# A two-layer recurrent block: value product and output product regrouped, sums in column groups, work of VectorE, ScalarE and GpSimd re-placed

**Trace summary.** One profiled execution on the slowest core, in us unless ns is written; L12 is line 12 of the kernel. 1 busy time (PEld: TensorE's weight loads), 2 busy tenths in 40 slices (PEclk: granted clock), 3 DMA queues, 4 the chain that ended last, 5 costly groups with the idle time before them and its releaser, 6 DMA issues. The chain is left out here.

```text
span 615.4 us, 17249 instructions
## 1 busy us (share of the span) xinstructions
PE 559.5 (91%) x6186; PEld 457.8 (74%) x6186; DVE 497.1 (81%) x1459; ACT 400.8 (65%) x842; POOL 347.3 (56%) x362
## 2 busy tenths in 40 slices
PE   3879999999989999999989999999999999899591
PEld 3458967788678877888678877788777886688571
DVE  5867398987889788996989778896989868697757
ACT  5626767666947768468766769378685678538252
POOL 4845156852597446962668425963569625664214
PEclk9869999999999999999999999999999999999887
DMA  8064014412143032521244130630334311450101
GB/s 253 3 200 113 2 35 138 108 36 70 36 164 114 0 103 40 166 74 31 73 140 122 19 100 13 163 107 12 92 98 128 55 35 35 140 140 1 35 0 35
DMA packets 47488, 49.68 MB, mean 81 GB/s; under 512 B 5952, under 2 KB 30528, under 8 KB 47296
## 3 DMA queue, kind: packets, MB, share of 16 engines
q1 hardware_dynamic: 47424, 48.75, 27.9%
HBM read 44.27 MB, written 4.46 MB: 79 GB/s over the span
## 5 line engine op out<-in xcount | busy, mean ns | idle before, releaser
L696 ACT ACTIVATE act_sq<-u 128x512 f32<-128x512 f32 x128 | 76.1, 624 | 106.9 <-DVE u L957 80.1
L492 PEld LDWEIGHTS bank_y<-late,act_sq 128*128 128x128 f32 x1024 | 124.7, 194 | 13.9 <-ACT act_sq L696 9.4
L492 PE MATMUL bank_y<-late,act_sq 128*128 128x128 f32 x1024 | 127.7, 278 | 3.6 <-ACT act_sq L696 3.6
L1299 POOL TENSOR_TENSOR kF<-kF,tot 128x256 f32<-128x256 f32 x96 | 89.0, 948 | 55.1 <-PE bank_c L469 28.9
L948 DVE TENSOR_TENSOR rF<-rF,tot 128x512 f32<-128x512 f32 x96 | 89.9, 977 | 13.5 <-PE bank_c L469 8.6
L957 DVE SCALAR_TENSOR_TENSOR u<-bank_h,cw_b 128x512 f32<-128x512 f32 x128 | 82.7, 681 | 19.9 <-ACT act_sq L696 13.2
L1269 POOL TENSOR_TENSOR rs<-ve,minus_half 128x4 f32<-128x4 f32 x32 | 34.8, 1088 | 58.0 <-DVE ve L916 57.8
L483 PE MATMUL bank_h<-xnT_hi,w_hi 128*128 128x512 f32 x128 | 58.8, 459 | 8.2 <-DVE u L957 3.7
L1370 POOL TENSOR_TENSOR o_out<-att,x 128x512 f32<-128x512 f32 x15 | 19.5, 1301 | 67.3 <-DVE att L1146 67.3
L484 PE MATMUL bank_h<-xnT_hi,w_lo 128*128 128x512 f32 x128 | 51.5, 402 | 0.0
L485 PE MATMUL bank_h<-xnT_lo,w_hi 128*128 128x512 f32 x128 | 51.4, 402 | 0.0
(11 more groups left out here) (176 smaller groups left out, 1348.4 us busy)
## 6 DMA issues: line engine op xcount, KB each, us to landing
cw_b<-cw_rows SPq DMA_DIRECT2D x128, 256.0 KB, 4.5
x_in<-x SPq DMA_DIRECT2D x16, 256.0 KB, 3.2
x_res<-x SPq DMA_DIRECT2D x16, 256.0 KB, 3.2
out<-o_out SPq DMA_DIRECT2D x16, 256.0 KB, 2.2
late<-in_late SPq DMA_DIRECT2D x1, 1024.0 KB, 8.8
cw_rows<-rootT SPq DMA_DIRECT2D x64, 4.0 KB, 1.4
vw<-in_w SPq DMA_DIRECT2D x1, 512.0 KB, 7.2
early<-in_early SPq DMA_DIRECT2D x1, 483.5 KB, 6.4
```

The costliest lines, as they stand in the source:

```text
L492: last = mm(at("moe", g)[:, j * P:(j + 1) * P], act_sq[g][:, j * P:(j + 1) * P], w2[:, e, :], start=(e == 0 and j == 0), stop=(e == E - 1) ...
L696: af(act_sq[g][:], u[g][:], ACT.Square).then_inc(done["act_sq"][g], 1)
L1299: tt(left, left, pairs(g, l)[:, :, 1:2].to_broadcast([P, G // (2 * half), half]), ALU.mult).then_inc(done["kF_level"][g], 1)
```

**Timings so far.**

- time, median of 3: 616.67 us (616.64 to 617.83)
- profiled execution: 617.2 us, span 615.4 us
- busy: PE, DVE, ACT, POOL: 91%, 81%, 65%, 56% of the span
- PE weight loads: 74%
- granted PE clock, mean: 0.974
- DMA share of 16 engines, main queue: 27.9%

**Computes.**

```python
# layer 0, xn = layernorm(x)
w = sigmoid(xn @ Wx @ Ww + bw); k = xn @ Wk; v = xn @ Wv; r = sigmoid(xn @ Wr)
state = (1 - w)[..., None] * state + k[..., None] * v[..., None, :]   # per token and head
out = einsum('bhd,bhde->bhe', r, state)
s = outs @ Wo
g = silu(moe(xn)); x = x + s * g
# layer 1, xn = layernorm(x)
q, k = relu(xn @ Wq.T + bq), relu(xn @ Wk.T + bk); v = xn @ Wv.T + bv
kv = einsum('bnhd,bnhp->bhdp', k, v); k_sum = k.sum(axis=1)
denom = maximum(einsum('bnhd,bhd->bnh', q, k_sum), 1e-6)[..., None]
out = einsum('bnhd,bhdp->bnhp', q, kv) / denom
s = layernorm(out + xn) * gamma + beta
g = silu(sigmoid(xr @ W_r.T) * (relu(xk @ W_k.T) ** 2 @ W_v.T)); x = x + s * g
```

**Change tried.**

- Values are the plain `v` (128 wide per token) instead of `vw` (256 wide). `mix` now takes the values as stationary operand and the scores as moving one, each head into its own 64 output rows, giving the transposed `yT`; ACT drains it, and a new product `mixed` multiplies it with `Wo`. The transposes of the next front stand between the mixes and these products.
- `kv_sums` runs as four products of 32 stationary columns and 72 moving ones in place of one of 128 by 129. A column of ones sits behind each head's 8 values; `kvm` becomes one DVE operation, and contexts are read head by head.
- The statistics of the input of the turn after next move on DVE from the tail to steps 5 and 6 of the main part; their power on POOL moves to the end of the main part. The loads of `x_in` move with them.
- The last multiplication of layer 1 (with `gate1`) moves from DVE to POOL, except in the last turn.
- ACT: `front_hi` and both value drains come before layer 1's rows, each lane's `ffn_k` drain before that lane's `front_r`, squares behind. POOL's r products wait for lane 1's `xn1`. PE: `front_values` before `tail_turned`.

```diff
 def mix(i, g):
-    writable(pe, i, g, "y")
+    writable(pe, i, g, "yT")
     drained(pe, i, g, "level7")
     for j in range(TILES):
-        o = at("y", g)[:, j * P:(j + 1) * P]
-        parts = [(a_diag[g][:, j, h, :], vw[g][:, j, h * P:(h + 1) * P]) for h in range(NH)]
-        if j % CH:
-            parts += [(a_off[g][:, j // CH, h, :], vw[g][:, j - 1, h * P:(h + 1) * P])
-                      for h in range(NH)]
-        for n, (s, v) in enumerate(parts):
-            last = mm(o, s, v, start=(n == 0), stop=(n == len(parts) - 1))
-    fills(last, g, "y")
+        for h in range(NH):
+            e = slice(h * HS, (h + 1) * HS)
+            last = mm(at("yT", g)[e, j * P:(j + 1) * P], v0[g][:, j, e], a_diag[g][:, j, h, :],
+                      start=True, stop=(j % CH == 0), skip_group_check=True)
+        for h in range(NH if j % CH else 0):
+            e = slice(h * HS, (h + 1) * HS)
+            last = mm(at("yT", g)[e, j * P:(j + 1) * P], v0[g][:, j - 1, e],
+                      a_off[g][:, j // CH, h, :], start=False, stop=True, skip_group_check=True)
+    fills(last, g, "yT")
+
+def mixed(i, g):
+    drained(pe, i, g, "yT")
+    token_product(i, g, "y", yT[g], WT["Wo"][:], range(TILES), P)

 # kv_sums
-            last = mm(at(name, g)[:, s * 256:s * 256 + P + 1], k_tok[g][:, j, :],
-                      v_tok[g][:, j, :], start=(c == 0), stop=(c == CH - 1))
+            for b in range(P // BLK):
+                rows = slice(b * BLK, (b + 1) * BLK)
+                last = mm(at(name, g)[rows, s * 256:s * 256 + HG * DEN], k_tok[g][:, j, rows],
+                          v_tok[g][:, j, b * HG:(b + 1) * HG, :], start=(c == 0), stop=(c == CH - 1),
+                          skip_group_check=True)

 # front_values (PE)
-        for m, name in enumerate(("vw_lo", "vw_hi")):
-            token_product(i, g, name, znT[g], w_vo[:], (2 * m, 2 * m + 1), NH * P)
+        token_product(i, g, "v", znT[g], WT["Wv0"][:], range(TILES), P)

 # end of PE's main
-    if next_front:
-        front_turned(i + 1)
     for g in both:
         mix(i, g)
+    for g in both:
+        if next_front:
+            front_turned(i + 1, g)
+        mixed(i, g)

 # PE turn
     front_products(i + 1)
+    front_values(i + 1)
     tail_turned(i)
-    front_values(i + 1)

 # ACT turn
     main(i, True, last_out)
+    mixed(i)
     front_first(i + 1)
+    for g in both:
+        front_values(i + 1, g)
     tail_rows(i)
     for g in both:
         tail_shift(i, g)
-    front_values(i + 1, 0)
     tail_q(i)
-    front_values(i + 1, 1)
     for g in both:
         tail_kv(i, g)
-    front_r(i + 1)
-    front_hi(i + 1)
+    for g in both:
+        tail_key(i, g)
+        front_r(i + 1, (g,))
     for g in both:
         tail_ffn(i, g)

 # DVE main, steps 5 and 6
+    if next_front and more and n == STATS_AT[g]:
+        (front_moments if g else front_sums)(i + 2, both, stats_step)
 # DVE turn
-    if more:
-        front_stats(i + 2, both, front_step)

 # POOL turn
     main(i, last_out)
+    if more:
+        front_rstd(i + 2, both)
     tail_gate(i)
+    ready(pool, i, LANES - 1, "xn1")
     front_rk(i + 1)
     front_r(i + 1)
     front_root(i + 1)
     front_lo(i + 1)
-    if more:
-        front_rstd(i + 2, both)
 # POOL add_residual
+    if not gated:
+        ready(pool, i, g, "gate1")
+        tt(o_out[g][:], s2[g][:], gate1[g][:], ALU.mult).then_inc(done["gated"][g], 1)
+        ready(pool, i, g, "gated")
+        o = o_out[g]
+    tt(o_out[g][:], o[:], x1[g][:], ALU.add).then_inc(done["out"][g], 1)
```

More of the change, by code:

```diff
@@ L51 @@
 AH, AD = 16, 8
+HG = BLK // AD
+DEN = AD + 1
 EPS = 1e-5
@@ L56 @@
 FILLS = {
-    "c0": ["xnT", "route", "decay", "r", "vw_hi", "level0", "level2", "level4", "level6"],
-    "c1": ["znT", "k", "vw_lo", "diag", "level1", "level3", "level5", "level7"],
-    "h": [f"h{e}" for e in range(E)] + ["y", "q", "kv_hi", "ffn_r", "ffn_v", "ctx_hi"],
+    "c0": ["xnT", "route", "decay", "r", "level0", "level2", "level4", "level6"],
+    "c1": ["znT", "k", "v", "diag", "level1", "level3", "level5", "level7"],
+    "h": [f"h{e}" for e in range(E)] + ["yT", "y", "q", "kv_hi", "ffn_r", "ffn_v", "ctx_hi"],
     "y": ["moe", "xn1T", "kv_lo", "ffn_k", "kvm", "ctx_lo"],
@@ L74, in own @@
     return f"last_{name}" if last and f"last_{name}" in WHERE else name
-EARLY = {"WxT": P, "Ww": P, "WvT0": P, "Wo": P, "ident": P, "Wk0": P, "Wr0": P, "routerT": Q,
+EARLY = {"WxT": P, "Ww": P, "Wv0": P, "Wo": P, "ident": P, "Wk0": P, "Wr0": P, "routerT": Q,
          "head_cols": Q, "ln_g": 1, "ln_b": 1, "bw": 1, "bq": 1, "pad_bias": 1, "mu_r": 1, "mu_k": 1}
 LATE = {"level_mask": LOW * BLK // 2, "diag_mask": BLK, "w2": E * P, "WqT": P, "WkvT": 2 * P, "fWrT": P,
-        "fWkT": P, "fWvT": P, "block_mask": P, "head_mask": AH}
+        "fWkT": P, "fWvT": P, "head_mask": AH * DEN}
 ROWS = {"bkv": 2 * P, "gamma": P, "beta": P}
 BIAS_AT = 0
+STATS_AT = (5, 6)
 NORM_AT = (1, 2)
@@ L150, in build @@
         w_decay = sb("w_decay", [P, P])
-        w_vo = sb("w_vo", [P, NH * P])
         rest_r, rest_k = sb("rest_r", [P, 1]), sb("rest_k", [P, 1])
@@ L181, in build @@
         a_off = lanes("a_off", [P, SEQ, NH, P])
-        vw = lanes("vw", [P, TILES, NH * P])
-        w1 = vw[1][:].rearrange("p j n -> p (j n)")
+        v0 = lanes("v0", [P, TILES, P])
+        yT = lanes("yT", [P, G])
+        w1_tile = sb("w1_tile", [P, E * W])
+        w1 = w1_tile[:]
         probsT = sb("probsT", [P, LANES, P])
@@ L215, in build @@
         k_tok = lanes("k_tok", [P, TILES, P])
-        v_tok = lanes("v_tok", [P, TILES, P + 1])
-        kvm = lanes("kvm", [P, SEQ, P + AH])
+        v_tok = lanes("v_tok", [P, TILES, AH, DEN])
+        kvm = lanes("kvm", [P, SEQ, AH * DEN])
         rden = lanes("rden", [P, TILES, AH])
@@ L254, in build @@
         dve_passed = sem("dve_passed")
-        names = ["act_sq", "bias0", "bias2", "centred", "expert_out", "gate1", "kF_level", "k_tok", "ksq",
+        last_shifted = sem("last_shifted")
+        names = ["act_sq", "bias0", "bias2", "centred", "expert_out", "gate1", "gated", "kF_level", "k_tok", "ksq",
                  "mv0", "mv1", "mv2", "out", "rd", "ysum", "rF0", "rF_level", "rk", "rstd0",
@@ L262, in build @@
         both_done = {n: sem(n + "_both_done") for n in ("share", "root2", "rootT")}
-        first_step = sem("first_step")
+        first_step, dve_stats_step = sem("first_step"), sem("dve_stats_step")
         block = ctx.enter_context(nc.Block())
@@ L372, in _, with turn @@
             main_rows(0, range(SLOTS, E))
-            with sp.Fori(1, TURNS - 1) as i:
-                x_in_used(i)
-                load(i + 1)
+            x_in_used(1)
+            load(2)
+            def turn(i, more=True):
                 x_res_used(i - 1)
@@ L379, in _ @@
                 main_rows(i, range(SLOTS, E))
+                if more:
+                    x_in_used(i + 1)
+                    load(i + 2)
                 store(i - 1)
+            with sp.Fori(1, TURNS - 2) as i:
+                turn(i)
+            turn(TURNS - 2, more=False)
             x_res_used(TURNS - 2)
@@ L394, in _ @@
             pe.wait_ge(early_loaded, 16)
[L395 to L400, removed]
+            mm(bank["h"][1][:, 0:P], WT["WxT"][:], WT["Ww"][:], start=True, stop=True).then_inc(prep_mm, 1)
             def transposes(i, g, name, src):
@@ L532, in context @@
                 for m, j in enumerate(tiles):
-                    last = mm(at(name, g)[:, m * 256:m * 256 + P + AH], qT[g][:, j * P:(j + 1) * P],
+                    last = mm(at(name, g)[:, m * 256:m * 256 + AH * DEN], qT[g][:, j * P:(j + 1) * P],
                               kvm[g][:, j // CH, :], start=True, stop=True)
@@ L537, in _, with front_turned @@
             both = range(LANES)
[L539 to L544, removed]
+            def front_turned(i, g):
+                ready(pe, i, g, "xn")
+                transposes(i, g, "xnT", xn[g])
+                ready(pe, i, g, "zn")
+                transposes(i, g, "znT", zn[g])
             def front_products(i):
@@ L628, in tail_context @@
                     context(i, g, "ctx_hi", (2, 3))
-            front_turned(0)
-            pe.wait_ge(prep_done, 4)
+            for g in both:
+                front_turned(0, g)
+            pe.wait_ge(prep_done, 2)
             front_products(0)
@@ L735, in front_norm, with front_first @@
                 last.then_inc(done["zn"][g], 1)
-            def front_first(i, high=False):
+            def front_first(i):
                 for g in both:
@@ L743, in front_first @@
                     drains(af(probsT[:, g, :], at("route", g)[:, 0:P], ACT.Sigmoid, bias=WT["pad_bias"][:]), g, "route")
-                if high:
-                    front_hi(i)
+                front_hi(i)
                 for g in both:
@@ L756, in front_hi, with front_r @@
                     af(xnT_hi[g][:], xnT[g][:], ACT.Copy).then_inc(done["xnT_hi"][g], 1)
-            def front_r(i):
```

(98 more changed lines are left out.)

**After the run.** Faster: a run takes 2.8% less time than it did.

| | before | after |
|---|---|---|
| time, median of 4 (lowest to highest) | 617.25 us (616.64 to 618.10) | 599.03 us (597.89 to 601.16) |
| ratio, 95% interval | | 0.9716 (0.9679 to 0.9754) |
| span of the profiled execution | 615.4 us | 596.1 us |
| PE busy / DVE busy | 559.5 / 497.1 us | 531.4 / 507.9 us |
| granted PE clock, mean | 0.974 | 0.975 |

What follows compares the result with a forecast made beforehand. The prediction took PE as the bound where the change acts, as far as ACT's list keeps up. A turn gains 3.6 less 1.2 less 0.1, 2.3 us; eight turns take 18.4 us off 616.7 us: 598 us, range 589 to 609 us.

Steps and rivals of the forecast that it cites:

- TensorE has nearly no gap, so its work counts as far as ScalarE's list keeps up: Tail and end of main part: PE busy 10.93, ACT 11.01 of 12 us; PE's time counts while ACT keeps up.
- 3.6 us less of products a turn: PE's changed products: values 1.8, mix with the Wo product 0.9, k-v sums 0.9 us less, together 3.6 us a turn.
- The half as wide values: Value products on PE, 28.9 us in the run, become half as wide: 14.4 us less, 1.8 us a turn.
- mix with the Wo product: PE's mix falls from 6.3 to 3.3 us a turn, the Wo product adds 2.1 us: 0.9 us less.
- the k-v sums: PE's k-v sums fall from 1.16 to 0.7 us a lane in four groups: 0.9 us less a turn.
- TensorE waits 1 to 1.5 us a turn for ScalarE to empty the banks of xn1T and q: Values ahead of layer 1's transposes: PE loses 3.6 us of covering products and waits 1 to 1.5 us for drains.
- 0.1 us of slip for the statistics: DVE's statistics, over 1.64 us with the moments, move where DVE is busy 3.22 of 6 us: 0.1 us allowed.
- The sum: Per turn 3.6 less 1.2 less 0.1 leaves 2.3 us; over eight turns 18.4 us off the whole kernel.
- The forecast's other side: ScalarE and the new waits take more than TensorE gains, 620 us: ACT and waits for yT and q drains take 4 us a turn against 3.6: 620 us; chance of slower 0.06.

**Why the prediction was right.**

- **Main cause, shown.** TensorE's products became shorter, and the freed time was kept because the other engines' work was put where TensorE no longer stops for it. Both are needed: with the new products alone the kernel took 614.3 us, with the new placing alone 620.5 us (slower than before), with both 599.0 us. The placing has two halves of about equal worth: beside the new products, the new order of ScalarE's and TensorE's lists alone gives 605.2 us, and the new places of the statistics and the last multiplication, with GpSimd's added wait, alone give 606.0 us. The forecast was 598 us, within 589 to 609 us.
- **Forecast: TensorE has nearly no gap, so its work counts as far as ScalarE's list keeps up.** This held. In a middle turn TensorE was busy 65.3 us instead of 68.4 us and idle 3.8 instead of 2.8 us; the turn fell from 71.2 to 69.1 us.
- **Forecast: 3.6 us less of products a turn.** The changed products gave 3.8 us, with terms off against each other. The half as wide values gave 1.7 us (forecast 1.8), mix with the Wo product 0.6 us (forecast 0.9), the k-v sums 1.5 us (forecast 0.9). The sums were mis-sized: a lane was put at 0.7 us and takes 0.38 us, with 36 columns in each product. Mix was misread on both sides: before, it was put at 6.3 us a turn from the busy time of one of its two groups, but the groups overlap and together take 5.5 us; after, it takes 2.8 us, not 3.3. The Wo product took its 2.1 us. And TensorE's whole busy time fell by 3.0 us only, because the queries, keys and values and the first score levels, which now have waits of TensorE ahead of or between them, took 0.7 us more; the forecast had nothing for that.
- **Forecast: TensorE waits 1 to 1.5 us a turn for ScalarE to empty the banks of xn1T and q.** It waits 0.30 and 0.81 us there, 1.1 us. Not forecast were 0.72 us ahead of the squares' product, behind ScalarE's copies into rF, which now come before the squares, and the end of the waits for ScalarE to empty the banks of the feed-forward keys (the key drains), 0.60 and 0.47 us. Net the idle time grew by 0.9 us, against 1.2 forecast.
- **Forecast: 0.1 us of slip for the statistics.** In the middle turns the part from the first expert's output product to the last one's end did not grow (31.10 us before, 31.06 to 31.10 after). But the term was incomplete: the move was priced as a cost alone. With the statistics put back into the tail the kernel took 604.8 us, so their new place is worth 5.7 us. The trace of that kernel shows where: GpSimd stands idle 5.33 us for VectorE's statistics, then spends 2.9 us on their power (the inverse root), and TensorE waits 1.0 us a turn for what GpSimd does behind it for the next turn's scores. Likewise the order of the lists was seen as a source of waits; with the old order alone put back the kernel took 606.0 us, 7.0 us more.
- **The sum.** 2.3 us a turn were forecast (3.6 less 1.2 less 0.1) and 2.1 us measured in the middle turns (3.0 less 0.9). The stretch up to the first turn's gate gained 2.6 us, the turn behind it 2.8 us and the last one up to a gate 3.2 us, the end nothing, and the whole came to 18.2 us. That it lies within 0.2 us of the 18.4 us forecast is luck: sizes that were missed cancelled. In the last of these turns the kernel before also waits 0.64 us for VectorE ahead of the contexts, and the kernel after does not; in the first stretch the granted clock differs too (0.50 before and 0.89 after, from 40 to 44 us).
- **The forecast's other side: ScalarE and the new waits take more than TensorE gains, 620 us.** It did not come for the whole change, but it is near: the placing alone gave 620.5 us, and the products alone lost most of their gain to waits and to the clock, which the forecast did not name. In that kernel TensorE waited 0.98 us for VectorE ahead of layer 1's transposes and 0.60 and 1.17 us for ScalarE's key drains, and its granted clock then fell to 0.5 for 3.4 us in six turns; its middle turns took 71.7 us. The one execution of ten that kept a mean clock of 0.975 took 607.6 us.

**What to carry to other kernels.**

Where one engine is busy in nearly every slice, shorten its work and look at once at what it will then wait for: here the same shorter products gave 3 us with the old order of ScalarE's and TensorE's lists and 12 us with one in which the drain that TensorE needs comes first. Price the move of an off-path operation also by who waits for it and what stands behind that (5.33 us of GpSimd waiting for the statistics and 2.9 us of work on them, ahead of what the next scores need), not only by where it lands. Busy times of groups that overlap can't be added: take them together before a sum is made of them (mix: 33.8 + 19.5 us by groups, 44.2 us together). And two changes that each do little or harm alone can be a gain together, so try them together before one is dropped.

**What the runs showed of the hardware.**

- TensorE's granted clock fell behind short gaps. After waits of 0.60 and 1.17 us, with 1.23 us of work in 3 us, it went from 1.0 to 0.5 (2.4 to 1.2 GHz) for 3.4 us, at a price of 1.0 us in a turn of 70 us. In the kernel before, waits of 0.60 and 0.47 us stood at the same place with 1.16 us of products between them, and the clock stayed at 1.00; there TensorE was busy 1.92 of 3 us. The Trainium skill, page "TensorE: Matmul & The Clock Gate", section "Why this matters for your kernels", warns of long idle gaps between bursts of matmuls; in this trace the longest single gap there was 1.17 us, and the clock fell all the same.
- It need not happen each time: the same two waits were followed by a low stretch in three turns of one kernel (the new products and places with the old order of the lists) and by none in the turns between.
- Matmuls that write different groups of output rows overlap on full contraction rows: the sums of both lanes, without a wait between them, take 1.95 us as 16 instructions of 129 columns (in the changed kernel with only them put back) and 0.77 us as 64 instructions of 36 columns in four groups, a factor of 2.5. With two groups of 64 rows, the 384 instructions of mix, 128 columns each, went from 44.2 to 22.7 us, a factor of 1.9. The Trainium skill, page "TensorEngine Tiling (Array Packing)", section "Theoretical Speedup", has up to 2 and up to 4 for these; the trace stays within that.
